# Centring the rows of two layers on DVE, in a four-layer graph kernel on eight cores

## The chip, the cores and the metric

The kernel runs as one program on the 8 cores of one Trainium2 chip. Each core takes 8 of the 64 graphs, and the cores exchange nothing. The metric is the device time of the slowest core in microseconds, the median of the runs shown. A core has TensorE (PE, matrix products), DVE (VectorE), ACT (ScalarE), POOL (GpSimd) and SP (SyncE, which here issues the DMAs); they run at the same time, each through its own list of instructions, and wait for one another by semaphores.

## What is computed

For each graph there are rows x (128x256), an adjacency matrix adj (128x128, about a quarter of it nonzero) and a mask. Four times, x becomes x + layer(h), where h = max(layernorm(x), 0), the layernorm having no gain and no offset:

```python
h = jnp.maximum(_layernorm(x), 0.0)     # (x - mean) / sqrt(var + 1e-5)
# layer 0: q, k = split(h @ Wqk); v = h @ Wv
#          w = sum(q * (adj @ (k * mask))) / 16; out = softmax(w * mask, over the rows) * v
# layer 1: q, k, v = h @ Wq + bq, ...; p = adj * exp(q @ k.T); out = (p / rowsum(p)) @ v
# layer 2: s = (h @ w) @ a; A = s_i + s_j; A = exp(leaky(8 * tanh(A / 8))) * adj
#          out = (A / rowsum(A) * rowsum(adj)) @ h @ w
# layer 3: H = (adj != 0); conv(x, W) = Dn * (H @ (Be * (H.T @ (x @ W)))) + b
#          out = conv(layernorm(relu(conv(h, W1))) * gamma + beta, W2) + h
```

## The kernel before

A core's 8 graphs are worked on as 4 pairs (g = 0 to 3; b is the graph within a pair). Rows lie on the 128 partitions. A step is a small piece of one layer for one pair, such as `turn1.2` (the transposes of layer 1 for pair 2). Each engine runs through its own list of steps, written out in `ORDER`; it is a fixed order, so an engine that waits for a step holds back all that is behind it. The loads are issued by SP in an order of their own, written out as code (lines 259 to 278). All inputs fit into the core's memory, so no load waits for a buffer.

Products are made of three terms from rounded parts: a value is split into a high part (ACT, steps `hi...`) and the rest (DVE or POOL, steps `lo...`), and TensorE multiplies high by low, low by high, high by high.

The layernorm of layer l for pair g goes thus:

- `stats` (line 596) and `aggr` (line 603), on DVE: mean and variance of each row.
- `eps` (line 609), on DVE: variance plus 1e-5. Then `rstd` (line 309), on POOL: its power -1/2.
- Layers 0, 2 and 3: `neg` (line 615), on DVE: minus the mean. Then `norm` (line 431), on ACT: max(x - mean, 0), one instruction for each graph. The factor rstd is applied later, by `gathered0`, `soft`, `s2`, `y2`, `scaleR` and `scaleH`.
- Layer 1: `shift1` on DVE and `norm1` on ACT (line 423), with the factor in it.
- `turn` (line 851), on TensorE: the transpose of H. `hi` on ACT (line 441) and `lo` on DVE (line 628) split it.

The start, in the order of TensorE's list: `m0` (product of the first weight block, wqk0), `turn0.0`, `gather0.0` (masked adjacency by H, line 974), `vecs` and `m1` (both from the second weight block, wqk1), and then `project0_a.0`, the first of the large products. That needs the low parts of m0 and wv0 (`lo_m0` on DVE, `lo_wv0` on POOL, line 303). `masked` on POOL (line 368) makes the masked adjacency from adjT and rstd. `has` and `binv` on DVE (lines 762 to 769) count the nonzero elements.

The softmax over the rows in layer 0: `turn_w` on TensorE, `wrow` on DVE (line 737), `exp0` on ACT, `prow` on DVE (line 746), `turn_soft` on TensorE (line 989), `soft` and `x1` on DVE.

Layer 2: `s2`, TensorE's `turn_s`, ACT's `tanh2`, DVE's `leaky` (line 811), ACT's `exp2`, DVE's `a2` (line 815), TensorE's `average2`, DVE's `x3`.

The end of layer 3, for each graph: `second_a` or `second_b` and `turn_sq` on TensorE, `var_h` on DVE (lines 644 to 651), `rstd_h` on POOL (line 392), `z` on DVE (line 657), `scatter` on TensorE (line 905), `out` on DVE (line 662). Then SP stores the pair.

## Time and profile before

| | |
|---|---|
| median of 3 runs | 106.33 us (106.16 to 106.65) |
| profiled execution | 105.61 us |
| its span, slowest core (core 3) | 103.5 us |
| spans of the 8 cores | 102.4 to 103.5 us |
| busy: PE, DVE, ACT, POOL | 97.0, 83.1, 72.5, 69.7 us |

The span goes from a core's first instruction to its last; the profiled execution's time holds some 2 us more around it. A busy time is the time in which an engine has an instruction in work. Instructions of one engine overlap a little, so a pair of them takes less than twice one.

### The profile page before, as it was taken

To read this page: it belongs to the slowest core of one execution; us is meant where nothing else is said; L and a number is where in the kernel's file an instruction comes from. 1 tells how busy PE (TensorE), PEld (TensorE's weight loads), DVE (VectorE), ACT (ScalarE), POOL (GpSimd) and SP (SyncE) were. 2 spreads that over 40 slices of the span, in tenths; PEclk is the share of its full clock that TensorE was granted. 3 is DMA by queue.
4 is the path that set the end of the run, shared out by engine and by line. 5 is a ranking of instruction groups with operands and counts; after the bars stand their busy time and mean duration, and the time that the engine had idled before them with its cause. 6 is when DMAs were issued, how large, how long until landed. Compare 5 with 4: busy or idle time off the path is not lost.

```text
span 103.5 us, 2262 instructions; the slowest of 8 cores (102.4 to 103.5 us)
## 1 busy us (share of the span) xinstructions
PE 97.0 (94%) x656; PEld 87.8 (85%) x656; DVE 83.1 (80%) x385; ACT 72.5 (70%) x181; POOL 69.7 (67%) x91
## 2 busy tenths in 40 slices
...
GB/s 35 289 226 238 322 341 186 274 160 24 0 0 3 0 3 0 10 0 0 0 0 6 0 0 0 0 0 3 6 0 3 0 0 0 6 0 13 89 101 203
DMA packets 3583, 6.57 MB, mean 64 GB/s; under 512 B 498, under 2 KB 1778, under 8 KB 3572
## 3 DMA queue, kind: packets, MB, share of 16 engines
...
q8 instruction: 5, 0.08, 0.3%
...
HBM read 5.39 MB, written 1.05 MB: 62 GB/s over the span
## 4 chain that ended last, share of the span: by engine, by line
PE 76%; DVE 9%; DMA 8%; issue 2%; SPq 2%; DVEq 0%
PE psum L855 68%; DMA raw<-in_wqk_dram 8%; PE psum L851 7%; DVE XA L662 1%; DVE H L657 1%; DVE XA L796 1%; DVE wrow L746 1%; PE psum L989 1%; DVE stats L596 1%; DVE hT L730 0%; DVE var L648 0%; DVE hT L645 0%; DVE m_lo L672 0%; SPq L257 0%; SPq L262 0%
## 5 line engine op out<-in xcount | busy, mean ns | idle before, releaser
L309 POOL TENSOR_TENSOR rstd<-var,minus_half 128x2 f32<-128x2 f32 x16 | 11.5, 723 | 12.4 <-DVE var L609 12.2
L628 DVE TENSOR_TENSOR hT_lo<-psum,hT_hi 128x512 fp32r<-128x512 f32 x16 | 10.8, 676 | 2.4 <-ACT hT_hi L580 2.3
L431 ACT ACTIVATE H<-XA,nmr 128x256 f32<-128x256 f32 x16 | 7.2, 500 | 6.9 <-DVE nmr L615 6.9
L441 ACT ACTIVATE hT_hi<-psum 128x512 fp32r<-128x512 f32 x12 | 7.2, 598 | 4.6 <-PE psum L851 4.6
L855 PE MATMUL psum<-pw_lo,hidden_hi 128*128 128x258 f32 x32 | 9.6, 300 | 0.1
L855 PE MATMUL psum<-hT_lo,pw_hi 128*128 128x256 f32 x32 | 9.5, 298 | 0.0
L855 PE MATMUL psum<-pw_hi,hidden_lo 128*128 128x258 f32 x32 | 9.1, 283 | 0.0
L855 PE MATMUL psum<-pw_hi,hidden_hi 128*128 128x258 f32 x32 | 9.0, 282 | 0.0
L855 PE MATMUL psum<-hT_hi,pw_lo 128*128 128x256 f32 x32 | 9.0, 280 | 0.0
L855 PE MATMUL psum<-hT_hi,pw_hi 128*128 128x256 f32 x32 | 8.9, 279 | 0.0
L855 PE MATMUL psum<-vy,eb 128*128 128x257 f32 x32 | 8.6, 390 | 0.1
L851 PE MATMUL psum<-ident,H 128*128 128x128 f32 x48 | 7.3, 275 | 0.0
L855 PE MATMUL psum<-mv_lo,hT_hi 128*128 128x512 f32 x16 | 7.0, 438 | 0.1
L471 ACT ACTIVATE hidden_hi<-psum,cols 128x256 fp32r<-128x256 f32 x16 | 6.7, 483 | 0.0
L460 ACT ACTIVATE raw<-psum,cols 128x256 f32<-128x256 f32 x16 | 6.7, 486 | 0.1
L636 DVE TENSOR_TENSOR hidden_lo<-raw,hidden_hi 128x512 fp32r<-128x512 f32 x8 | 6.1, 760 | 0.7 <-ACT raw L460 0.5
L851 PEld LDWEIGHTS psum<-ident,H 128*128 128x128 f32 x48 | 5.6, 140 | 1.3 <-issue 0.5
L313 POOL TENSOR_TENSOR hT<-hT_hi,hT_lo 128x512 f32<-128x512 f32 x4 | 5.3, 1332 | 1.9 <-DVE hT_lo L628 1.9
L596 DVE BATCH_NORM_STATS2 stats<-XA 128x6 f32<-128x256 f32 x14 | 5.2, 415 | 1.7 <-DMA XA<-in_x_dram 1.6
L399 POOL TENSOR_TENSOR xb<-XB,rows 128x512 f32<-128x512 f32 x4 | 5.3, 1316 | 1.9 <-DVE XB L753 1.9
L855 PEld LDWEIGHTS psum<-pw_lo,hidden_hi 128*128 128x128 f32 x32 | 6.0, 189 | 0.4 <-issue 0.3
L855 PE MATMUL psum<-mv_hi,hT_hi 128*128 128x512 f32 x16 | 6.3, 395 | 0.0
...
## 6 DMA issues: line engine op xcount, KB each, us to landing
...
```

The lines of the kernel that those rows point to most:

```text
L309: gp.tensor_tensor(rstd[g][:, :], var[g][:, :], minus_half[:, :], ALU.pow).then_inc(s_ln[g], 1)
L313: gp.tensor_tensor(hT[g][:, :, :, :], hT_hi[g][:, :, :, :].bitcast(F32), hT_lo[g][:, :, :, :].bitcast(F32), ALU.add).then_inc(s_full, 1)
L399: gp.tensor_tensor(xb[g][:, :, :], XB[g][:, :, :], wide(bv_bc), ALU.add).then_inc(s_xv, 1)
L431: last = sc.activation(H[g][:, b, :], X[l][g][:, b, :], ACT.Relu, bias=nmr[g][:, b:b + 1])
L441: sc.activation(hT_hi[g][:, :, :, :], quarters(g, A), ACT.Copy).then_inc(s_hi[l], 1)
L460: last = sc.activation(hidden[g][:, k, :, :], src[:, i, :, :], ACT.Relu, bias=b1_col[:, k:k + 1])
L471: last = sc.activation(hidden_hi[g % 2][:, k, :, :], src[:, i, :, :], ACT.Relu, bias=b1_col[:, k:k + 1])
L596: last = v.bn_stats(stats[g][:, b, :], src[:, b, :])
L628: v.tensor_tensor(hT_lo[g][:, :, :, :].rearrange("p c b n -> p (c b n)"), flat(g, A), hT_hi[g][:, :, :, :].bitcast(F32).rearrange("p c b n ...
L636: v.tensor_tensor(hidden_lo[g % 2][:, half, :, :], hidden[g][:, half, :, :], hidden_hi[g % 2][:, half, :, :].bitcast(F32), ALU.subtract).t ...
L851: return nc.tensor.transpose(dst, src, ident[:, :])
L855: last = mm(dst, a, b, start=(i == 0), stop=(i == len(terms) - 1))
```

## The change

On DVE, a new `centre` makes max(x - mean, 0) in one `tensor_scalar` for each graph, for layers 0 and 2. Its steps are called `norm0` and `norm2`, stand in DVE's list, and are gone from ACT's. The steps `neg0` and `neg2` are gone. Layer 3 keeps `neg3` and ACT's `norm3`, layer 1 is as it was. `binv` takes the maximum for each graph in an instruction of its own instead of both in one. SP's loads now come from a list as well, in another order. All four other lists are ordered anew. In the diff, the old lists are left out; they stand above.

```diff
--- before.py
+++ after.py
@@ -20,56 +20,56 @@
 ORDER = {
+    "sync": """
+        wqk0 x_b x_a wqk1 adjT.0 cols wv0 x.1 x.2 adjT.1 mask_rows x.3 adjT.2 w2 rows wv1 adjT.3 w32 w31 adj
+    """,
     "tensor": """
...
+        m0 turn0.0 m1 gather0.0 vecs project0_a.0 turn0.1 gather0.1 project0_b.0 project0_a.1 turn_w.0
+        project0_b.1 turn0.2 turn0.3 turn_soft.0 gather0.2 gather0.3 turn_w.1 project0_b.2 project0_a.2
+        turn_soft.1 gram.0 project0_a.3 turn_w.2 turn1.0 gram.1 project0_b.3 turn_soft.2 mix1.0 turn_w.3
+        turn1.1 values1a.0 values1b.0 scores1.0 turn_soft.3 mix1.1 average1.0 gram.2 values1a.1 turn1.2
+        values1b.1 bw2 scores1.1 mix1.2 values1a.2 turn2.0 average1.1 values1b.2 turn1.3 scores1.2 hidden2.0
+        gram.3 average1.2 turn_s.0 mix1.3 turn2.1 values1a.3 average2.0 values1b.3 scores1.3 turn2.2 turn_D.0
+        hidden2.1 average1.3 turn_s.1 hidden2.2 gather.0 turn_s.2 average2.1 turn2.3 first_0.0 first_1.0
+        turn_D.1 hidden2.3 average2.2 turn_s.3 second_b.0 gather.1 second_a.0 turn_D.2 average2.3 first_1.1
+        gather.2 turn_sq.0 first_0.1 turn_D.3 first_1.2 first_0.2 gather.3 second_a.1 second_b.1 first_0.3
+        turn_sq.1 scatter_a.0 first_1.3 scatter_b.0 second_a.2 turn_sq.2 second_b.2 second_a.3 turn_sq.3
+        second_b.3 scatter_a.1 scatter_b.1 scatter_b.2 scatter_a.2 scatter_a.3 scatter_b.3
     """,
     "vector": """
...
+        stats0.0 aggr0.0 norm0.0 eps0.0 has.0 binv.0 lo0.0 lo_m0 stats0.1 aggr0.1 eps0.1 stats0.2 norm0.1
+        aggr0.2 lo_m1 eps0.2 stats0.3 lo0.1 has.1 aggr0.3 w0_a.0 w0_b.0 norm0.2 norm0.3 binv.1 wrow.0 eps0.3
+        wa prow.0 out_vecs w0_b.1 soft.0 w0_a.1 x1.0 lo0.2 stats1.0 wrow.1 aggr1.0 eps1.0 lo0.3 prow.1 w0_b.2
+        shift1.0 soft.1 w0_a.2 x1.1 has.2 stats1.1 wrow.2 aggr1.1 eps1.1 lo1.0 prow.2 shift1.1 w0_a.3 soft.2
+        w0_b.3 x1.2 has.3 stats1.2 wrow.3 aggr1.2 lo1.1 prow.3 eps1.2 deg.0 binv.2 soft.3 p1.0 binv.3 shift1.2
+        x1.3 x2.0 stats1.3 stats2.0 lo1.2 aggr2.0 aggr1.3 norm2.0 eps2.0 eps1.3 asum shift1.3 p1.1 out_bw2
+        x2.1 lo2.0 stats2.1 lo1.3 p1.2 deg.1 aggr2.1 s2.0 norm2.1 x2.2 leaky.0 stats2.2 a2.0 aggr2.2 norm2.2
+        eps2.1 lo2.1 x3.0 stats3.0 aggr3.0 eps3.0 p1.3 neg3.0 scaleG.0 s2.1 lo2.2 eps2.2 x2.3 leaky.1 stats2.3
+        s2.2 a2.1 aggr2.3 norm2.3 lo3.0 eps2.3 leaky.2 x3.1 lo2.3 stats3.1 a2.2 aggr3.1 lo_h_0.0 eps3.1 neg3.1
+        scaleG.1 s2.3 lo_h_1.0 x3.2 leaky.3 stats3.2 deg.2 aggr3.2 a2.3 eps3.2 neg3.2 lo3.1 scaleG.2 deg.3
+        x3.3 stats3.3 aggr3.3 neg3.3 lo3.2 eps3.3 lo_h_1.1 var_h_a.0 scaleG.3 var_h_b.0 lo_h_0.1 lo3.3 z_b.0
+        z_a.0 lo_h_0.2 lo_h_1.2 var_h_a.1 var_h_b.1 lo_h_0.3 out_a.0 out_b.0 lo_h_1.3 z_a.1 var_h_a.2 z_b.1
+        var_h_b.2 z_a.2 var_h_a.3 z_b.2 var_h_b.3 out_a.1 z_a.3 out_b.1 z_b.3 out_a.2 out_b.2 out_a.3 out_b.3
     """,
     "scalar": """
...
+        hi_m0 hi0.0 hi_wv0 gathered0.0 hi_m1 hi0.1 gathered0.1 exp0.0 hi0.2 hi_wv1 hi0.3 gathered0.2 exp0.1
+        gathered0.3 norm1.0 hi1.0 exp0.2 gram_out.0 norm1.1 u1.0 hi1.1 gram_out.1 exp0.3 hi_w2 exp1.0 v1.0
+        u1.1 norm1.2 gram_out.2 hi1.2 exp1.1 v1.1 u1.2 norm1.3 hi2.0 hi_w31 hi1.3 exp1.2 v1.2 gram_out.3
+        tanh2.0 y2.0 exp2.0 u1.3 hi2.1 hi_w32 exp1.3 v1.3 hi2.2 norm3.0 scaleR.0 tanh2.1 y2.1 exp2.1 scaleH.0
+        hi3.0 tanh2.2 hi2.3 y2.2 exp2.2 hi_h_0.0 relu_0.0 relu_1.0 hi_h_1.0 norm3.1 scaleR.1 tanh2.3 y2.3
+        scaleH.1 exp2.3 hi3.1 square_1.0 square_0.0 norm3.2 scaleR.2 scaleH.2 relu_1.1 hi3.2 hi_h_1.1 norm3.3
+        hi_h_0.1 relu_0.1 scaleR.3 square_0.1 relu_1.2 square_1.1 hi3.3 relu_0.2 hi_h_0.2 hi_h_1.2 square_0.2
+        square_1.2 relu_0.3 hi_h_0.3 square_0.3 relu_1.3 hi_h_1.3 square_1.3 scaleH.3
     """,
     "gpsimd": """
...
+        rstd0.0 masked.0 bqk lo_wv0 rstd0.1 masked.1 scaled.0 rstd0.2 masked.2 rstd0.3 masked.3 scaled.1
+        lo_wv1 xv.0 rstd1.0 beta rstd1.1 full1.0 gamma rstd1.2 scaled.2 full1.1 xv.1 xv.2 rstd1.3 scaled.3
+        rstd2.0 full1.2 lo_w2 xv.3 full1.3 rstd2.1 lo_w31 rstd3.0 xb.0 rstd2.2 rstd2.3 lo_w32 rstd3.1 xb.1
+        xb.2 rstd3.2 sqsum.0 xbh.0 xbh.1 rstd3.3 xb.3 rstd_h_b.0 xbh.2 rstd_h_a.0 sqsum.1 sqsum.2 rstd_h_b.1
+        rstd_h_a.1 sqsum.3 rstd_h_a.2 rstd_h_b.2 xbh.3 rstd_h_a.3 rstd_h_b.3
     """,
 }
 LN = (0, 4, 9, 13)
-SHIFTED = {0: 1, 2: 2, 3: 3}
 WARM_UPS = 9
@@ -250,32 +250,37 @@
 
         @block.sync
         def _(sp):
-            def x_pair(g):
-                sp.dma_start(XA[g][:, :, :], x[g]).then_inc(s_x[g], 16)
-
-            def adjT_pair(g):
-                sp.dma_start(adjT[g][:, :, :], adjT_in[g]).then_inc(s_adjT[g], 16)
-
-            sp.dma_start(raw[0][:, :], wqk0_in).then_inc(s_wqk0, 16)
-            sp.dma_start(XA[0][:, 0, :], x[0][:, 0, :]).then_inc(s_x[0], 16)
-            sp.dma_start(XA[0][:, 1, :], x[0][:, 1, :]).then_inc(s_x0b, 16)
-            sp.dma_start(cols[:, :], cols_in).then_inc(s_cols, 16)
-            adjT_pair(0)
-            sp.dma_start(raw[1][:, :], wqk1_in).then_inc(s_wqk1, 16)
-            sp.dma_start(wv0[:, :, :], wv0_in).then_inc(s_wv0, 16)
-            x_pair(1)
-            adjT_pair(1)
-            x_pair(2)
-            adjT_pair(2)
-            sp.dma_start(mask_rows[:, :, :], mask_rows_in).then_inc(s_mrows, 16)
-            x_pair(3)
-            adjT_pair(3)
-            sp.dma_start(wv1[:, :, 0:D], wv1_in).then_inc(s_wv1, 16)
-            sp.dma_start(rows[:, :], rows_in.broadcast_to([P, rows_in.shape[1]])).then_inc(s_rows, 16)
-            sp.dma_start(w2[:, :, 0:D], w2_in).then_inc(s_w2, 16)
-            sp.dma_start(adj[:, :, :, :], adj_in).then_inc(s_adj, 16)
-            sp.dma_start(raw[3][:, :], w32_in.rearrange("p k d -> p (k d)")).then_inc(s_w32, 16)
-            sp.dma_start(raw[2][:, :], w31_in.rearrange("p c h -> p (c h)")).then_inc(s_w31, 16)
+            for step, g in program("sync"):
+                if step == "x" and g > 0:
+                    sp.dma_start(XA[g][:, :, :], x[g]).then_inc(s_x[g], 16)
+                if step == "x_a":
+                    sp.dma_start(XA[0][:, 0, :], x[0][:, 0, :]).then_inc(s_x[0], 16)
+                if step == "x_b":
+                    sp.dma_start(XA[0][:, 1, :], x[0][:, 1, :]).then_inc(s_x0b, 16)
+                if step == "adjT":
+                    sp.dma_start(adjT[g][:, :, :], adjT_in[g]).then_inc(s_adjT[g], 16)
+                if step == "cols":
+                    sp.dma_start(cols[:, :], cols_in).then_inc(s_cols, 16)
+                if step == "wqk0":
+                    sp.dma_start(raw[0][:, :], wqk0_in).then_inc(s_wqk0, 16)
+                if step == "wqk1":
+                    sp.dma_start(raw[1][:, :], wqk1_in).then_inc(s_wqk1, 16)
+                if step == "wv0":
+                    sp.dma_start(wv0[:, :, :], wv0_in).then_inc(s_wv0, 16)
...
             for g in range(NG):
                 for b in range(PAIR):
                     sp.wait_ge(s_out[b], g + 1)
@@ -426,7 +431,7 @@
 
             def centre(l, g):
 
-                act.wait_ge(s_neg[g], SHIFTED[l])
+                act.wait_ge(s_neg[g], 1)
                 for b in range(PAIR):
                     last = sc.activation(H[g][:, b, :], X[l][g][:, b, :], ACT.Relu, bias=nmr[g][:, b:b + 1])
                 last.then_inc(s_h[l], 1)
@@ -563,9 +568,8 @@
                     sc.activation(ea[g][:, :, :], eb[g][:, :, :], ACT.Exp, scale=8.0).then_inc(s_e2, 1)
                 if step == "norm1":
                     normalise(g)
-                for l in SHIFTED:
-                    if step == f"norm{l}":
-                        centre(l, g)
+                if step == "norm3":
+                    centre(3, g)
                 if step == "scaleR":
                     act.wait_ge(s_GD, g + 1)
                     act.wait_ge(s_ln[g], LN[3] + 4)
@@ -614,6 +618,12 @@
                 for b in range(PAIR):
                     last = v.tensor_scalar(nmr[g][:, b:b + 1], mv[g][:, b, 0:1], -1.0, None, ALU.mult)
                 last.then_inc(s_neg[g], 1)
+
+            def centre(l, g):
+                dve.wait_ge(s_ln[g], LN[l] + 2)
+                for b in range(PAIR):
+                    last = v.tensor_scalar(H[g][:, b, :], X[l][g][:, b, :], mv[g][:, b, 0:1], 0.0, ALU.subtract, ALU.max)
+                last.then_inc(s_h[l], 1)
 
             def shift_of(g):
                 dve.wait_ge(s_ln[g], LN[1] + 4)
@@ -704,8 +714,10 @@
                         aggregate(l, g)
                     if step == f"eps{l}":
                         variance_of(l, g)
-                    if step == f"neg{l}":
-                        minus_mean_of(l, g)
+                    if step == f"norm{l}":
+                        centre(l, g)
+                if step == "neg3":
+                    minus_mean_of(3, g)
                 if step == "shift1":
                     shift_of(g)
                 if step == "asum":
@@ -764,7 +776,9 @@
                     last.then_inc(s_has, 1)
                 if step == "binv":
                     dve.wait_ge(s_has, g + 1)
-                    v.tensor_scalar(cnt1[g][:, :], cnt[g][:, :], 1.0, None, ALU.max).then_inc(s_binv, 1)
+                    for b in range(PAIR):
+                        last = v.tensor_scalar(cnt1[g][:, b:b + 1], cnt[g][:, b:b + 1], 1.0, None, ALU.max)
+                    last.then_inc(s_binv, 1)
                     dve.wait_ge(s_binv, 2 * g + 1)
                     v.reciprocal(binv[g][:, :], cnt1[g][:, :]).then_inc(s_binv, 1)
                 if step == "deg":
```

## Rows read from the trace of the kernel before

**Rows 1.** The page, part 1: busy us (share of the span) xinstructions.

```profile
PE 97.0 (94%) x656; PEld 87.8 (85%) x656; DVE 83.1 (80%) x385; ACT 72.5 (70%) x181; POOL 69.7 (67%) x91
```

**Rows 2.** Busy time by stage: stretch, its length, each engine's busy us, clock, DMA.

```profile
21.80:60.00 38.20, 38.11 (x267) 34.77 (x267) 36.11 (x168) 30.10 (x77) 32.06 (x30) 1.00 0.02 8
60.00:95.60 35.60, 35.35 (x279) 33.93 (x278) 30.28 (x130) 32.78 (x85) 24.91 (x25) 1.00 0.01 1
```

**Rows 3.** Timeline, start: start us, us, engine, line, operation [idle before <-releaser].

```profile
8.87 1.10 PE L855 MATMUL psum<-H,adm 128*128 128x256 f32 x4 [0.46 <-POOL adm L368]
10.89 1.05 PE L855 MATMUL psum<-cols,raw 128*128 128x1 f32 x8 [0.92 <-DMA raw<-in_wqk_dram]
11.53 0.63 ACT L415 ACTIVATE mv_hi<-wv 128x512 fp32r<-128x512 f32 x1 [2.00 <-DMA wv<-in_wv_dram]
12.03 1.98 PE L855 MATMUL psum<-raw 128*128 128x257 f32 x8
12.24 1.27 POOL L303 TENSOR_TENSOR mv_lo<-wv,mv_hi 128x512 fp32r<-128x512 f32 x1 [3.52 <-ACT mv_hi L415]
13.66 0.58 PE L855 MATMUL psum<-mv_lo,hT_hi 128*128 128x512 f32 x1
```

**Rows 4.** Timeline of core 1: its head and the first large product.

```profile
core 1 of [0, 1, 2, 3, 4, 5, 6, 7], span 102.5 us
...
12.79 0.58 PE L855 MATMUL psum<-mv_lo,hT_hi 128*128 128x512 f32 x1
```

**Rows 5.** Timeline of TensorE about `average2.1`.

```profile
61.99 1.05 PE L855 MATMUL psum<-Gr,H 128*128 128x128 f32 x8
63.14 0.70 PE L855 MATMUL psum<-vy,eb 128*128 128x257 f32 x2
```

**Rows 6.** The chain that ended last: start us, us, what.

```profile
21.03 0.73 DVE wrow L746
...
21.80 0.22 PE psum L989
...
62.54 0.08 DVE mv L603
...
62.78 0.32 DVE eb L815
```

**Rows 7.** Timeline of the tail, DVE and POOL.

```profile
97.17 0.48 DVE L657 SCALAR_TENSOR_TENSOR H<-psum,rstd_h,bw 128x256 f32<-128x256 f32 x1
...
98.44 0.55 POOL L392 TENSOR_TENSOR rstd_h<-var,minus_half 128x1 f32<-128x1 f32 x1 [0.66 <-DVE var L651]
98.60 0.90 DVE L657 SCALAR_TENSOR_TENSOR H<-psum,rstd_h,bw 128x256 f32<-128x256 f32 x2
...
99.42 1.41 DVE L662 TENSOR_TENSOR XA<-psum,xb 128x256 f32<-128x256 f32 x4
```

**Rows 8.** Groups by line, ACT: busy us, mean ns of one, idle before.

```profile
L431 ACT ACTIVATE H<-XA,nmr 128x256 f32<-128x256 f32 x16 | 7.2, 500 | 6.9 <-DVE nmr L615 6.9
```

**Rows 9.** Groups by line, DVE.

```profile
L826 DVE SCALAR_TENSOR_TENSOR XB<-psum,ratio,XA 128x256 f32<-128x256 f32 x8 | 3.5, 479 | 0.1
...
L615 DVE TENSOR_SCALAR nmr<-mv 128x1 f32<-128x1 f32 x24 | 2.5, 145 | 0.0
...
L822 DVE TENSOR_SCALAR ratio<-asum,inv 128x1 f32<-128x1 f32 x8 | 1.3, 209 | 0.3 <-DVE inv L818 0.2
```

**Rows 10.** Line 746's instructions: duration ns min/median/max, first and last start.

```profile
L746 DVE TENSOR_SCALAR wrow<-erow,einv x4: 274/274/717, 21.0 to 36.5; 2x128 f32<-2x128 f32 x4
```

**Rows 11.** Timeline about `binv.2`, POOL and DVE.

```profile
36.64 0.74 POOL L359 TENSOR_TENSOR raw<-raw 128x256 f32<-128x256 f32 x1
36.71 0.69 DVE L767 TENSOR_SCALAR cnt<-cnt 128x2 f32<-128x2 f32 x1
```

**Rows 12.** Busy time in two more stretches, as rows 2.

```profile
45.00:60.00 15.00, 15.00 (x116) 14.29 (x114) 14.61 (x61) 13.07 (x36) 13.35 (x13) 1.00 0.00 1
80.00:85.00 5.00, 5.00 (x44) 4.97 (x43) 2.73 (x11) 5.00 (x14) 5.00 (x5) 1.00 0.00 0
```

**Rows 13.** Timeline of POOL, one long operation.

```profile
47.67 2.41 POOL L303 TENSOR_TENSOR pw_lo<-raw,pw_hi 128x1024 fp32r<-128x1024 f32 x1
```

More of the change, by code:

```diff
@@ L22 @@
 ORDER = {
+    "sync": """
+        wqk0 x_b x_a wqk1 adjT.0 cols wv0 x.1 x.2 adjT.1 mask_rows x.3 adjT.2 w2 rows wv1 adjT.3 w32 w31 adj
+    """,
     "tensor": """
-        m0 turn0.0 gather0.0 vecs m1 project0_a.0 turn0.1 gather0.1 project0_b.0 project0_a.1 turn_w.0
-        project0_b.1 turn0.2 turn_soft.0 gather0.2 turn0.3 gather0.3 turn_w.1 project0_a.2 project0_b.2
-        turn_soft.1 project0_a.3 turn_w.2 turn1.0 gram.0 project0_b.3 gram.1 turn_soft.2 mix1.0 values1a.0
-        turn1.1 turn_w.3 scores1.0 values1b.0 values1a.1 mix1.1 turn_soft.3 average1.0 gram.2 turn1.2
@@ L28 @@
-        scores1.1 values1b.1 bw2 mix1.2 turn2.0 values1a.2 average1.1 scores1.2 values1b.2 turn1.3 hidden2.0
-        gram.3 turn_s.0 average1.2 turn2.1 mix1.3 values1a.3 average2.0 scores1.3 values1b.3 turn2.2 turn_D.0
-        hidden2.1 average1.3 turn_s.1 hidden2.2 gather.0 average2.1 turn_s.2 turn2.3 first_0.0 first_1.0
-        turn_D.1 hidden2.3 average2.2 turn_s.3 second_b.0 turn_D.2 gather.1 second_a.0 average2.3 first_1.1
-        gather.2 turn_sq.0 turn_D.3 first_0.1 first_0.2 gather.3 first_1.2 second_b.1 second_a.1 first_0.3
@@ L33 @@
-        turn_sq.1 first_1.3 second_a.2 turn_sq.2 scatter_a.0 scatter_b.0 second_b.2 second_a.3 turn_sq.3
-        scatter_a.1 second_b.3 scatter_b.1 scatter_b.2 scatter_a.2 scatter_a.3 scatter_b.3
+        m0 turn0.0 m1 gather0.0 vecs project0_a.0 turn0.1 gather0.1 project0_b.0 project0_a.1 turn_w.0
+        project0_b.1 turn0.2 turn0.3 turn_soft.0 gather0.2 gather0.3 turn_w.1 project0_b.2 project0_a.2
+        turn_soft.1 gram.0 project0_a.3 turn_w.2 turn1.0 gram.1 project0_b.3 turn_soft.2 mix1.0 turn_w.3
```

42 lines of the change are left out of this document (14 added, 28 removed).

## The prediction, made before the changed kernel was run

> **What bounds the kernel now.** I read the page's busy shares first: TensorE is busy 94% of the span, so the question is where its other 6% lie [rows 1]. The busy times by stage answer it: between 21.8 and 95.6 us TensorE is idle 0.09 + 0.25 us in 73.8 us, while DVE is busy 36.11 of 38.20 us in the first part [rows 2]. The middle is a packed queue on TensorE with DVE close behind; time can only be won at its two ends and in the few places where the packing is loose.
>
> The front end is read in the timeline of the slowest core [rows 3]. TensorE waits for the second weight block until 10.89, runs `vecs` (10.89 to 12.0) and `m1` (from 12.03), and enters the packed part with `project0_a.0` at 13.66. That step also needs the low part of `wv0`: the block has landed by 11.53 (ACT had waited 2.00 us for it), is rounded in 0.63 us, and POOL's subtraction of 1.27 us from 12.24 ends at 13.51. So two chains, one from wqk1 and one from wv0, arrive within 0.15 us of each other. How much the front end counts is shown by another core: core 1 starts the same matmul at 12.79 and ends its span 1.0 us before core 3 [rows 4]: 102.5 - 12.79 = 89.7 and 103.5 - 13.66 = 89.8. Whatever moves that start moves the end one to one.
>
> In the middle, one loose place: TensorE issues eight 128x128 products from 61.99 and the next only at 63.14, and a product of that form waits for `a2.1` on DVE [rows 5]; the chain of waits has DVE there, with the aggregates of `aggr2.3` (62.54 to 62.78) directly before the multiplication that is awaited [rows 6].
>
> In the tail, DVE works almost without a gap from `z_b.2` at 97.17 to the four last outputs at 99.42 to 100.83; POOL's last reciprocal root runs from 98.44 and `z_a.3`, `z_b.3` from 98.60 [rows 7].
>
> **The change, part by part.**
>
> *Norm moved to DVE.* Eight pairs leave ACT at 0.500 us an instruction [rows 8], 16 x 0.5 = 8 us less queueing overlap. On DVE eight pairs of negative means go; an instruction is 0.145 us [rows 9] and a pair takes 0.21. What comes is `tensor_scalar`, 128x256, SBUF to SBUF, with a per-partition operand. No row has it, so it is bounded. Upper end: `scalar_tensor_tensor` of the same size, 0.479 each [rows 9], some 0.88 a pair. Lower end: the 2x128 `tensor_scalar` with a pointer takes 0.274 [rows 10] against 0.209 for one element with a pointer [rows 9], so 127 elements cost 0.065, 0.51 ns each; 256 elements make 0.209 + 0.13 = 0.34, a pair about 0.61 with the overlap of neighbours. I take 0.61, since it is the same operation. Net on DVE: 8 x (0.61 - 0.21) = +3.2 us, or 8 x (0.88 - 0.21) = +5.4 at the upper end. Of this four pairs fall into layer 0 and four into layer 2.
>
> *Does it meet POOL?* The same kind of instruction (one SBUF source, even length) once took 0.69 for two elements, ending with POOL's 0.74 us addition beside it [rows 11], where a single element takes 0.145 [rows 9]; the 2x128 one took 0.717 once against a median of 0.274 [rows 10]. So such an instruction can be held until a POOL tensor operation ends. The Trainium skill says so as a rule (SBUF — State Buffer, section "SBUF: two separate sides"): DVE in a two-port mode and GpSimd take an exclusive lock on a shared port pair, and the loser blocks for the whole instruction. By that rule the new instructions would be the most exposed in the kernel; this is a rival below. Against it speaks the new order: `eps2.0`, `eps2.1` and `eps2.3` stand behind `norm2.0`, `norm2.1` and `norm2.3`, and POOL's list has `rstd1.3`/`rstd2.x` next, which waits for exactly those eps steps. POOL is parked while the norms run. In layer 0, `norm0.0`, `norm0.2` and `norm0.3` are covered the same way; `norm0.1` can meet `masked.1`. I book 0 for it, upper end 0.6. The split of `binv` into single elements takes away its case of about 0.5 us.
>
> *Loads and the start of TensorE's list.* wqk1 is issued one place behind x instead of behind cols and adjT.0: two issue slots, 0.94 us earlier, and 140 KB fewer ahead. I expect it 0.7 us earlier (bounds 0.4 and 1.3). But `m1` now precedes `gather0.0`, which before ran in the wait. From wqk1 on, TensorE must do m1 (1.63), gather (1.0 to 1.1, as from 8.87) and vecs (1.1), 3.7 us, where before it was 2.8. 10.89 - 0.7 + 3.7 = 13.9 against 13.66. The wv0 chain is unchanged (same bytes ahead, `masked.0` and `bqk` before it on POOL end near 11.3), so an earlier wqk1 cannot bring the start below 13.5. adjT.0 comes later, and `has.0` waits for it with `lo0.0` and `lo_m0` queued behind on DVE; both end about 12.7, before 13.5, so this is hidden; without that cover it would cost what they exceed it by. Term: +0.15 (bounds 0 and +0.5). `turn0.0` comes earlier, but waits for nothing that matters.
>
> *Order around `turn_soft.0`.* TensorE can run the step only when the multiplication of 0.73 us from 21.03 ends [rows 6]. In the new DVE list `norm0.2`, `norm0.3`, `binv.1` and `wa` stand before `prow.0` (1.2 + 0.4 + 0.75 us), `lo_m1` has gone ahead; TensorE's list has `turn0.3` (0.45) as further cover, and the 0.45 us that the 2x128 multiplication lost to POOL may go. Term +0.1 (bounds -0.4 and +0.8).
>
> *Layers 1 and 2.* `a2.1` now stands ahead of `aggr2.3`: 0.24 us off the chain that TensorE waits for [rows 6]. H of layer 2 no longer goes through ACT's queue (ACT lost 6.9 us waiting for means [rows 8]; with POOL's and TensorE's lists that gives some slack). Term -0.4 (bounds -1.0 and +1.2, the latter rival C).
>
> *Tail.* `scatter_a.1` stands behind `second_b.3`, so the last big product ends about 0.3 us earlier, and `z_a.2` (0.45 [rows 7]) has left the stretch between turn_sq.3 and the end, with `var_h_b.3` next after `z_b.2`. POOL's last root then starts about 0.4 us earlier, and so do the last z and the four outputs. Term -0.45 (bounds -0.7 and 0).
>
> Sum: +0.15 + 0.1 - 0.4 - 0.45 = -0.6 us. The profiled execution took 105.61 us (span 103.5 and 2.1 around it) and would take 105.0; the median shown is 106.33, 0.7 above it, so in the median 105.7.
>
> **The rivals.**
>
> A, the forecast: 105.7, own range 104.7 to 105.8 (the upper end is where it can be told from no change). For it: the tail is a DVE queue of which one piece is taken out, and the middle has a queue on both neighbours.
>
> B, no measurable change: the front end loses what the tail wins (+0.5 and -0.45), TensorE stays packed between. 106.33 - 0.1 = 106.2. For it: 0.34 us of idle in 73.8 [rows 2] leave little to win; less than 0.5% (0.53 us) can hardly be told from no change in this kernel.
>
> C, slower, DVE becomes the bound in layer 2. From 45 to 60 us DVE is idle 0.40 of 15 us [rows 12]. Three norm pairs there are +1.2, so 0.8 too much, 1.6 with the upper price. The place is TensorE's `average1`/`average2` and `turn2` steps; it decides once DVE's lag exceeds what the lists put between the producer and TensorE's step. 106.33 + 1.2 (between the two) + 0.15 + 0.1 - 0.45 - 0.3 = 107.0. Against it: DVE has 2.27 us idle from 80 to 85 [rows 12], and a lag that TensorE doesn't feel is paid back there.
>
> D, slower, the norms are held by POOL. POOL's long operations in this stretch take up to 2.41 us [rows 13]. If two of the layer 2 pairs and one of layer 0 meet one halfway, that is 3 x 0.5 to 1.0 on a DVE without reserve, on top of part of C: 107.6.
>
> **How the numbers follow.** Chances: A 0.48, B 0.28, C 0.16, D 0.08. The range goes from 104.7 (106.33 - 0.6, with the middle at -1.0 instead of -0.4, the tail at -0.7 instead of -0.45 and the start at 0) to 107.1 (C). Faster by over 0.5%: 0.48; within: 0.29 (B and the edges); slower: 0.23 (C and D).
>
> **What would show it.** `norm` rows on DVE of 0.34 us each (0.48 would be the upper price; rows over 0.7 are holds, D). The start of `project0_a.0` on the slowest core at 13.5 to 14.0. TensorE idle between 21.8 and 95.6 no more than 0.5 us (C if 1 us or more, with DVE as releaser in 45 to 65). ACT busy about 65 instead of 72.5 us, DVE about 86 instead of 83.1. From the last `second_b.3` to the end 0.3 to 0.5 us less. Wrong would be a start after 14.3, or a norm row far above 0.48.

## The result, and the profile after

The changed kernel is slower: 107.18 us (median of 20 runs, 105.89 to 108.34) against 105.73 us for the kernel before in the same set (20 runs). The ratio is 1.0104, 95% interval 1.0079 to 1.0129. I had forecast 105.7 us, 0.6% faster, with 104.7 to 107.1 as the range. The medians of this document hold all executions, while a ratio leaves out those in which one die's cores were over 1% longer at a lower granted clock, or the time was over 1.5% above the kernel's fastest. The profiled execution took 105.89 us, with spans of 103.3 to 104.1 us. The sign was wrong; the chance that I gave to "slower" was 0.23.

Below, besides the ratio (which is about the slowest of eight cores), I use the median span over all cores and executions of a kernel, since it moves less from run to run. It is 102.7 to 102.8 us for the kernel before in each of the four sets in which it was run beside an experiment, and 104.0 for the changed one: +1.2 us.

The page of the changed kernel, busy us (share of the span) xinstructions, beside [rows 1]:

```profile
PE 95.2 (92%) x656; PEld 86.5 (83%) x656; DVE 86.7 (83%) x389; ACT 65.3 (63%) x165; POOL 69.5 (67%) x91
```

DVE and ACT came out as forecast (about 86 and 65). The busy times by stage, with the columns of [rows 2]:

```profile
21.80:60.00 38.20, 36.23 (x252) 32.38 (x251) 36.60 (x164) 25.16 (x65) 29.30 (x31) 1.00 0.02 7
60.00:95.60 35.60, 35.60 (x287) 34.55 (x286) 32.07 (x137) 33.52 (x88) 28.00 (x27) 1.00 0.02 9
```

TensorE is idle 1.97 us in the first stage, where it was idle 0.09 [rows 2]; the second stage is full. So the loss lies between 21.8 and 60 us. TensorE's waits (line, what for: us in total, times, longest) say for whom:

```profile
PE psum L865 <- DVE H L625: 2.5, 1, 2.5
PE psum L1003 <- DVE wrow L758: 1.0, 1, 1.0
PE psum L924 <- POOL ones L294: 1.0, 1, 1.0
PE psum L869 <- DVE eb L803: 0.7, 1, 0.7
```

The wait of 2.5 us is for the first norm at the start (TensorE goes on at 9.13 us), the third is for the warm-up's operand; both lie ahead of the packed part. The second and the fourth are new. The timeline of DVE and POOL at the second one (start us, us, engine, line, operation):

```profile
30.84 0.69 DVE L638 TENSOR_TENSOR hT_lo<-psum,hT_hi 128x512 fp32r<-128x512 f32 x1
...
30.98 0.70 POOL L314 TENSOR_TENSOR rstd<-var,minus_half 128x2 f32<-128x2 f32 x1 [0.43 <-DVE var L613]
...
31.62 1.36 DVE L758 TENSOR_SCALAR wrow<-erow,einv 2x128 f32<-2x128 f32 x1
...
31.64 1.26 POOL L318 TENSOR_TENSOR hT<-hT_hi,hT_lo 128x512 f32<-128x512 f32 x1
...
33.04 0.22 PE L1003 MATMUL psum<-ident,wrow 2*128 2x2 f32 x1 [1.03 <-DVE wrow L758]
```

`prow.2`, 2x128 elements, takes 1.36 us instead of 0.274 [rows 10]. It ends at 32.98, 0.08 us after POOL's `full1.0` (31.64 + 1.26 = 32.90). Both start 0.02 us apart, and not by chance: `full1.0` (full value of a rounded operand from its two parts) waits for `lo1.0`, and in the new DVE list `prow.2` is the step directly behind `lo1.0`. What sets the hundredths is the step before: `eps1.1`, directly ahead of `lo1.0`, releases POOL's `rstd1.1`, and that takes as long (0.70 us) as `lo1.0` (0.69), so that `full1.0` follows just when `prow.2` does. The same again 20 us later, with `p1.2` directly behind `lo1.3`, and `full1.3`, which `lo1.3` releases:

```profile
51.18 1.27 POOL L318 TENSOR_TENSOR hT<-hT_hi,hT_lo 128x512 f32<-128x512 f32 x1 [0.28 <-DVE hT_lo L638]
...
51.23 1.51 DVE L803 TENSOR_TENSOR eb<-ea,adjT 128x256 f32<-128x256 f32 x1
...
52.79 0.92 PE L869 MATMUL psum<-vy,eb 128*128 128x257 f32 x3 [0.72 <-DVE eb L803]
```

In the old DVE list, `prow.2` stood ahead of `lo1.0`, and `p1.2`, `neg2.1`, `eps2.1`, `s2.0` ahead of `lo1.3`. All eight cores show both holds: `prow.2` takes 1.35 to 1.37 us on them and `p1.2` 1.50 to 1.51. There are shorter holds besides (`p1.0` 0.68 us, later `lo_h` steps 0.9 to 1.2); TensorE shows no wait for these. The norms themselves, the ones I had worried about, are not held at all in this kernel:

```profile
L625 DVE TENSOR_SCALAR H<-XA,mv x16: 317/348/355, 8.4 to 65.3; 128x256 f32<-128x256 f32 x16
```

### The profile page after: what moved, and what is told of

Read it like the earlier page. It is cut to its first block, busy times and chain, and to the rows that moved or that the text cites. A ratio compares the mean times of both kernels' runs of the same rounds, so it can differ in the third digit from the quotient of the medians.

```text
span 104.1 us, 2250 instructions; the slowest of 8 cores (103.3 to 104.1 us)
## 1 busy us (share of the span) xinstructions
PE 95.2 (92%) x656; PEld 86.5 (83%) x656; DVE 86.7 (83%) x389; ACT 65.3 (63%) x165; POOL 69.5 (67%) x91
## 4 chain that ended last, share of the span: by engine, by line
PE 77%; DVE 9%; DMA 8%; issue 1%; SPq 1%; ACT 1%; DVEq 0%; ACTq 0%
PE psum L869 69%; DMA raw<-in_wqk_dram 8%; PE psum L865 7%; DVE XA L672 1%; DVE eb L803 1%; DVE wrow L758 1%; DVE H L667 1%; DVE hT_lo L638 1%; PE psum L1003 1%; DVE stats L600 1%; DVE XB L765 1%; SPq L257 0%; DVE hT L742 0%; SPq L259 0%; ACT ea L546 0%
## 5 line engine op out<-in xcount | busy, mean ns | idle before, releaser
L869 PEld LDWEIGHTS psum<-vy,eb 128*128 128x128 f32 x32 | 5.5, 190 | 1.7 <-DVE eb L803 1.1
L730 DVE BATCH_NORM_STATS2 stats<-XA 128x6 f32<-128x256 f32 x1 | 0.4, 428 | 7.3 <-DMA XA<-in_x_dram 7.3
L869 PE MATMUL psum<-mv_hi,hT_lo 128*128 128x512 f32 x16 | 6.3, 391 | 0.0
L869 PEld LDWEIGHTS psum<-hT_lo,pw_hi 128*128 128x128 f32 x32 | 6.0, 188 | 0.2 <-issue 0.2
```

The lines of the kernel that those rows point to most:

```text
L869: last = mm(dst, a, b, start=(i == 0), stop=(i == len(terms) - 1))
```

## The experiments

Theory H: the two holds make the kernel slower, and without them the change would be about what was forecast. Rival C: DVE is the bound, since norms were added to it. Rival N: the norm's own way is at fault (held, or too dear). Ratios are to the kernel before, run in the same set.

**prow in two pieces.** I thought that an odd length would take `prow` out of the form that can be held.

```diff
-v.tensor_scalar(wrow[g][:, :], erow[g][:, :], einv[g][:, :], None, ALU.mult).then_inc(s_prow, 1)
+v.tensor_scalar(wrow[g][:, 0:P - 1], erow[g][:, 0:P - 1], einv[g][:, :], None, ALU.mult)
+v.tensor_scalar(wrow[g][:, P - 1:P], erow[g][:, P - 1:P], einv[g][:, :], None, ALU.mult).then_inc(s_prow, 1)
```

> The changed kernel, with prow's multiplication (2x128, 274 ns when not held, 1.36 us once, beside POOL's full1.0) made as two instructions of 127 and 1 element, so that none has an even length. Theory P (the DVE instruction is held by POOL's tensor operation because it reads and writes through two ports): the 1.36 us row becomes about 0.34 + 0.2 us, TensorE's wait of 1.03 us before turn_soft.2 falls under 0.3, total 0.6 to 1.0 us less than the changed kernel. Rival Q (the hold is only DVE being late, load and not port): the row stays long or the wait stays, total within 0.2 us of the changed kernel, or worse by the added instructions.

Measured: 109.34 us, ratio 1.0257 (1.0194 to 1.032), median core span 105.75. The row of the first piece:

```profile
L758 DVE TENSOR_SCALAR wrow<-erow,einv x4: 273/275/1358, 23.9 to 39.6; 2x127 f32<-2x127 f32 x4
```

127 elements take the same 273 ns as 128, and are held as before (1.358 us). The expectation missed: an odd length does not change the form. (The Trainium skill, VectorE: DVE Perf Modes, section "What auto-detection actually checks", gives the condition as outermost non-unit dimensions both even or equal; here source and destination are equal, so this run agrees with it.) The run says nothing against H, as the hold was never taken away. It is 1.75 us longer in the core span than the changed kernel. Some of that is a third hold, on `lo_h_1.0` (1.60 us, TensorE waits 1.1 us for it), which three later runs show too; the rest is open.

**One guard: POOL's full1.3 after p1.2.** The guard moves POOL, not DVE.

```diff
 def full(l, g):
     pool.wait_ge(s_lo[l], g + 1)
+    if g == 3:
+        pool.wait_ge(s_p1, 3)
```

> The changed kernel, in which POOL's full1.3 also waits until DVE's p1.2 is done (both are released by lo1.3; p1.2 took 1.51 us instead of 0.41 beside it). No work is changed. Theory P: p1.2 takes 0.4 us, TensorE's wait of 0.72 us before average1.2 goes, total 0.5 to 0.8 us less than the changed kernel; full1.3 starts 0.5 us later, which scores1.3 does not feel. Rival Q: p1.2 stays above 1 us, or TensorE waits for scores1.3 instead, no gain.

Measured: 106.79 us, ratio 1.0117 (1.0085 to 1.0149); the ratio doesn't tell it from the changed kernel, but the median core span is 103.2 (-0.8), and TensorE's idle time from 21.8 to 95.6 falls from 1.97 to 1.39 us. `p1.2` is no longer held; `prow.2` still is (1.37 us). In `p1.2`'s place one norm of pair 1 in layer 2 (`norm2.1`) now meets `full1.3`: 0.66 us instead of 0.348, on all eight cores. The later kernels that have this guard and the norm on DVE show the same.

**Both guards.**

```diff
 def full(l, g):
     pool.wait_ge(s_lo[l], g + 1)
+    if g == 0:
+        pool.wait_ge(s_prow, 6)
+    if g == 3:
+        pool.wait_ge(s_p1, 3)
```

> The changed kernel with the guard of a2 and the like for full1.0, which waits for prow.2. Theory P: both holds go, TensorE's idle time between 21.8 and 95.6 us falls from 1.97 us to about 0.3, total 1.3 to 1.8 us less than the changed kernel, so about 0.3 to 0.7 below the kernel before. Rival Q (DVE's added 3.6 us of work is the cause): TensorE idles elsewhere, total at most 0.5 less than the changed kernel.

Measured: 105.22 us, ratio 0.9967 (0.9925 to 1.0008), median core span 101.95: 2.05 us under the changed kernel and 0.85 under the kernel before. The timeline of this kernel at the two places, POOL now behind DVE:

```profile
32.20 0.27 DVE L762 TENSOR_SCALAR wrow<-erow,einv 2x128 f32<-2x128 f32 x1
...
32.61 1.29 POOL L322 TENSOR_TENSOR hT<-hT_hi,hT_lo 128x512 f32<-128x512 f32 x1 [0.36 <-DVE wrow L762]
...
50.57 0.42 DVE L807 TENSOR_TENSOR eb<-ea,adjT 128x256 f32<-128x256 f32 x1
...
51.14 1.26 POOL L322 TENSOR_TENSOR hT<-hT_hi,hT_lo 128x512 f32<-128x512 f32 x1 [0.95 <-DVE eb L807]
```

And its busy times from 21.8 to 95.6 us:

```profile
21.80:95.60 73.80, 73.46 (x553) 68.90 (x552) 68.50 (x309) 58.89 (x152) 58.95 (x61) 1.00 0.03 10
```

TensorE is idle 0.34 us, just as in the kernel before, although DVE is busy 68.50 us there against 36.11 + 30.28 = 66.39 [rows 2]. That falsifies C: the norms' extra work on DVE is all there, and it doesn't make TensorE wait.

**The norm alone, in the old orders.** The new `norm0` and `norm2` stand where `neg0` and `neg2` stood in the old DVE list; all other lists are the old ones.

```diff
-... neg0.0 ... neg2.0 ...            (vector, old list)
+... norm0.0 ... norm2.0 ...
-norm0.0 ... norm2.0 ...              (scalar, old list)
```

> The kernel before, in all its old orders, with only the norm of layers 0 and 2 moved to DVE at the place of neg. Theory P: the move by itself costs DVE 3.2 us; without new orders some of the sixteen instructions stand beside POOL's additions (lo_w31 at 47.7 to 50.1 and lo_w32 at 55.5 to 57.7) and are held up to 2 us, so it is slower than the kernel before by 1 to 3 us. Theory Q (the move is harmless, the new orders alone cost the time): within 0.5 us of the kernel before.

Measured: 111.72 us, ratio 1.0527 (1.0463 to 1.059), median core span 108.05. Line 629 is the norm here; its row, then two of its pairs in the timeline beside POOL, and TensorE's next matmul:

```profile
L629 DVE TENSOR_SCALAR H<-XA,mv x16: 341/348/1983, 6.4 to 69.1; 128x256 f32<-128x256 f32 x16
...
43.75 1.29 POOL L322 TENSOR_TENSOR hT<-hT_hi,hT_lo 128x512 f32<-128x512 f32 x1 [1.26 <-DVE hT_lo L642]
44.25 1.21 DVE L629 TENSOR_SCALAR H<-XA,mv 128x256 f32<-128x256 f32 x2
...
57.69 2.20 POOL L312 TENSOR_TENSOR pw_lo<-raw,pw_hi 128x1024 fp32r<-128x1024 f32 x1
58.06 2.25 DVE L629 TENSOR_SCALAR H<-XA,mv 128x256 f32<-128x256 f32 x2
...
60.36 0.66 PE L867 MATMUL psum<-ident,H 128*128 128x128 f32 x4 [0.97 <-DVE H L629]
```

So rival N is a real danger: a pair of 0.61 us becomes 1.21 and 2.25 us beside POOL, and a single norm lasts up to 1.983. In the changed kernel no norm is held, as the prediction had argued from its order. The holds explain 0.6 + 1.6 us of the 5.3 lost; beside them TensorE waits for other late steps of DVE (`s` 0.9 us, `XB` 0.8, H of other pairs), and the whole sum I did not take apart.

**prow in a form that isn't held.** `prow` gets an accumulated output that nobody uses; the form that does this is a little slower and, as I supposed, not one that can be held.

```diff
-v.tensor_scalar(wrow[g][:, :], erow[g][:, :], einv[g][:, :], None, ALU.mult).then_inc(s_prow, 1)
+v.tensor_scalar(wrow[g][:, :], erow[g][:, :], einv[g][:, :], 0.0, ALU.mult, ALU.add,
+                accum_out=psumrow[g][:, :]).then_inc(s_prow, 1)
```

> The changed kernel, with prow's multiplication in the form that also sums its row (accum_out): same 2x128 source, same place, same POOL neighbour full1.0, but one element per cycle, as `has` has it (0.28 us for 128 elements, never held in any trace so far). Theory P (only an instruction that uses both ports is held): the row takes 0.34 + 0.08 us even beside full1.0, TensorE's wait before turn_soft.2 goes, 1.0 to 1.4 us less than the changed kernel (a core's median span 102.6 to 103.0 instead of 104.0). Rival R (any DVE instruction of one SBUF source is held beside POOL): it stays 1.3 us, no gain.

Measured: 107.11 us, ratio 1.015 (1.0086 to 1.0214), median core span 104.4. The mechanism is shown and the gain is missing. The timeline at `prow.2`, then 39 us later (`issue` in a bracket means that the engine waited for nothing that the profile shows):

```profile
32.13 0.34 DVE L758 TENSOR_SCALAR_CACHE_REDUCE wrow<-erow,einv 2x128 f32<-2x128 f32 x1
...
32.15 1.28 POOL L318 TENSOR_TENSOR hT<-hT_hi,hT_lo 128x512 f32<-128x512 f32 x1
...
70.83 0.16 DVE L823 TENSOR_TENSOR s<-psum,rstd 128x2 f32<-128x2 f32 x1
...
71.04 1.27 POOL L407 TENSOR_TENSOR xb<-XB,rows 128x512 f32<-128x512 f32 x1
...
71.26 1.60 DVE L646 TENSOR_TENSOR hidden_lo<-raw,hidden_hi 128x512 fp32r<-128x512 f32 x1 [0.27 <-issue]
...
73.00 0.36 PE L870 MATMUL psum<-pw_lo,hidden_hi 128*128 128x258 f32 x1 [1.13 <-DVE hidden_lo L646]
```

Again both start within 0.02 us, and now DVE takes 0.34 us in full parallel to POOL's 1.28, with POOL's step left where it was; TensorE's wait for `prow.2` is gone. But `lo_h_1.0`, 0.69 us in the changed kernel and there started just before POOL's `xb.1`, now starts behind it and is held for 0.92. The same place in the changed kernel:

```profile
71.16 0.16 DVE L822 TENSOR_TENSOR s<-psum,rstd 128x2 f32<-128x2 f32 x1
71.24 0.69 DVE L646 TENSOR_TENSOR hidden_lo<-raw,hidden_hi 128x512 fp32r<-128x512 f32 x1
71.46 1.62 POOL L407 TENSOR_TENSOR xb<-XB,rows 128x512 f32<-128x512 f32 x1
```

It looks as if the hold taken away had shifted the phase of DVE against POOL. The traces say otherwise: `xb.1` starts 0.21 to 0.32 us behind DVE's step `s` in both kernels. What is new is a pause of DVE of 0.27 us between `s` and `lo_h_1.0`, in which it waits for nothing that the profile shows. All eight cores of all five kernels with an altered `prow` have it (0.27 to 0.30 us), the one in two pieces too, in which no hold was taken away. No core of the changed kernel has it, and none of the kernels with only guards, swapped steps or old loads, although these did lose their holds. What the altered ones share is one DVE instruction more for each pair (the second piece, or the reading of the accumulator). Why they pause at this place stays open. So TensorE wins 1.03 us at `prow.2` and waits 1.13 at `lo_h_1.0`; the other 0.3 us of the median core span I did not find.

**One guard and the one-port prow.**

```diff
-v.tensor_scalar(wrow[g][:, :], erow[g][:, :], einv[g][:, :], None, ALU.mult).then_inc(s_prow, 1)
+v.tensor_scalar(wrow[g][:, :], erow[g][:, :], einv[g][:, :], 0.0, ALU.mult, ALU.add,
+                accum_out=psumrow[g][:, :]).then_inc(s_prow, 1)
 def full(l, g):
     pool.wait_ge(s_lo[l], g + 1)
+    if g == 3:
+        pool.wait_ge(s_p1, 3)
```

> The changed kernel with c1's prow for all pairs and the guard of full1.3 behind p1.2: meant as the best version. Theory P: as a3 or 0.1 to 0.4 us faster, since the hold of 0.37 us on prow.3 goes too and full1.0 is not delayed; a core's median span 101.6 to 102.0 us.

Measured: 106.50 us, ratio 1.0074 (1.0027 to 1.012), median core span 103.8. Both old holds are gone, and the new one on `lo_h_1.0` stands (1.58 us at 70.56, TensorE waits 1.1 us for it). H as I had put it, "no holds, no loss", didn't come out here, because the place of the third hold wasn't in it.

**The third hold: two guards against it.** Both start from the kernel of the run before. In the first, POOL's `xb.1` waits for `lo_h_0.0`; in the second, since that was the wrong half, for `lo_h_1.0`.

```diff
 if step == "xb":
     pool.wait_ge(s_X[3], g + 1)
+    if g == 1:
+        pool.wait_ge(s_hid_lo[0], 1)
```

```diff
-        pool.wait_ge(s_hid_lo[0], 1)
+        pool.wait_ge(s_hid_lo[1], 1)
```

> The kernel with the one-port prow and the guard on full1.3, with one guard more: POOL's xb.1 waits until DVE's lo_h_0.0 is done. Theory M (ending one hold moved DVE's phase so that lo_h_0.0 fell beside xb.1, and that new hold of 0.92 us took the gain): lo_h_0.0 is unheld (0.7 us), TensorE no longer waits 1 us for it, and the median span of a core falls from 103.8 to 102.6 to 103.2. Rival: the lost time of that kernel is the dearer prow form or something else; the span stays at 103.6 or more although the hold is gone.

> As d2_one_port_two_guards, but POOL's xb.1 waits for lo_h_1.0 instead of lo_h_0.0: in that run lo_h_0.0 had long been done (68.99 to 69.64) and the held instruction (70.78, 1.60 us, beside POOL's xb from 70.56) was lo_h_1.0, so the guard was on the wrong step. Theory M (this new hold takes the gain): lo_h_1.0 is at 0.65 to 0.7 us, TensorE's wait of 1.1 us for it goes, and the median span of a core falls from 103.6 to 102.5 to 103.0, about where both guards or the swapped lists are. Rival: POOL's xb.1, 0.9 us later, meets DVE's next instruction or TensorE waits elsewhere; span at 103.4 or more.

Measured: with the wrong half 106.66 us, ratio 1.0033 (0.9993 to 1.0072), median core span 103.6, and the hold stands. With the right one 105.50 us, ratio 0.9951 (0.9906 to 0.9995), median core span 102.7. The timeline of first the wrong, then the right guard:

```profile
70.56 1.27 POOL L411 TENSOR_TENSOR xb<-XB,rows 128x512 f32<-128x512 f32 x1
...
70.78 1.60 DVE L650 TENSOR_TENSOR hidden_lo<-raw,hidden_hi 128x512 fp32r<-128x512 f32 x1 [0.27 <-issue]
...
72.53 0.36 PE L874 MATMUL psum<-pw_lo,hidden_hi 128*128 128x258 f32 x1 [1.13 <-DVE hidden_lo L650]
```

```profile
71.01 0.69 DVE L650 TENSOR_TENSOR hidden_lo<-raw,hidden_hi 128x512 fp32r<-128x512 f32 x1 [0.28 <-issue]
...
71.85 2.71 POOL L411 TENSOR_TENSOR xb<-XB,rows 128x512 f32<-128x512 f32 x2 [0.94 <-DVE hidden_lo L650]
...
71.85 0.36 PE L874 MATMUL psum<-pw_lo,hidden_hi 128*128 128x258 f32 x1 [0.23 <-DVE hidden_lo L650]
```

One wait, moved from one half to the other, is worth 0.9 us of span: what the hold is long. DVE's pause of 0.28 us is still there; `xb.1` now simply waits until `lo_h_1.0` is done. The miss was useful as a control, since the same wait in the wrong place gave nothing that can be told from none.

**Two neighbours swapped in DVE's list, no guard.** If the cause is the order, mending the order alone must do.

```diff
-... eps1.1 lo1.0 prow.2 shift1.1 ... stats2.1 lo1.3 p1.2 deg.1 ...
+... eps1.1 prow.2 lo1.0 shift1.1 ... stats2.1 p1.2 lo1.3 deg.1 ...
```

> The changed kernel with two neighbours swapped in DVE's list and nothing else: prow.2 ahead of lo1.0 and p1.2 ahead of lo1.3, so that the step that releases POOL's full1 no longer stands ahead of a step that can be held by it. No guard. Theory H (the two holds of some 1.1 us each are what makes the changed kernel slower): both rows are unheld (0.28 and 0.42 us), and the median span of a core comes near the guarded version's, 102.0 to 102.6 against some 104.0. What it costs: lo1.0 and lo1.3 start 0.28 and 0.42 us later. Rival R (the guards helped by shifting POOL's work, not by ending the holds; or the swapped steps only meet the next POOL operation): a row is still held or TensorE waits as long for lo1, and the span stays at 103.5 or more.

Measured: 105.66 us, ratio 0.9971 (0.993 to 1.0011), median core span 102.9. The timeline at both places:

```profile
31.79 0.28 DVE L763 TENSOR_SCALAR wrow<-erow,einv 2x128 f32<-2x128 f32 x1
32.00 0.67 DVE L643 TENSOR_TENSOR hT_lo<-psum,hT_hi 128x512 fp32r<-128x512 f32 x1
...
32.75 1.29 POOL L323 TENSOR_TENSOR hT<-hT_hi,hT_lo 128x512 f32<-128x512 f32 x1 [0.63 <-DVE hT_lo L643]
...
50.70 0.43 DVE L808 TENSOR_TENSOR eb<-ea,adjT 128x256 f32<-128x256 f32 x1 [0.71 <-ACT ea L551]
51.04 0.68 DVE L643 TENSOR_TENSOR hT_lo<-psum,hT_hi 128x512 fp32r<-128x512 f32 x1
...
51.80 1.26 POOL L323 TENSOR_TENSOR hT<-hT_hi,hT_lo 128x512 f32<-128x512 f32 x1 [1.50 <-DVE hT_lo L643]
```

Both holds are gone, and with them the loss against the kernel before, but for 0.15 us of span. (`prow.2`, 31.79 to 32.07, lies inside POOL's `rstd1.1` here, 31.37 to 32.11, and isn't held: it was `full1.0` that held it.) The rival (the guards helped by moving POOL's work) falls together with the one-port `prow`, where POOL's step hadn't moved and TensorE's wait went all the same. The span stayed 0.3 us above my bounds (102.0 to 102.6): DVE waits 0.71 us for ACT before `p1.2`, and `lo1.3`, which could have run in that gap, now stands behind it. TensorE's idle time from 21.8 to 95.6 is 0.94 us here, 0.34 with both guards.

**All three guards on the changed kernel.**

```diff
     pool.wait_ge(s_lo[l], g + 1)
+    if g == 0:
+        pool.wait_ge(s_prow, 6)
+    if g == 3:
+        pool.wait_ge(s_p1, 3)
...
     pool.wait_ge(s_X[3], g + 1)
+    if g == 1:
+        pool.wait_ge(s_hid_lo[0], 1)
```

> The kernel with both guards (full1.0 after prow.2, full1.3 after p1.2), with one more: POOL's xb.1 after lo_h_0.0. In the twice guarded kernel lo_h_0.0 was not held, so theory M says no change: median span of a core 101.8 to 102.2, ratio to the kernel before 0.993 to 1.000, and the repetition in this set says how the guarded version stands to the kernel before. Rival: the guard puts POOL's xb.1 and what is behind it late (xb.2, sqsum.0) and costs 0.3 us or more.

Measured: 105.67 us, ratio 0.9973 (0.9936 to 1.0009), median core span 102.2. It confirms the twice guarded kernel in another set (0.9967); the third guard neither costs nor gives.

**The loads.** Both guards, and SP's list in the old order.

```diff
-wqk0 x_b x_a wqk1 adjT.0 cols wv0 x.1 x.2 adjT.1 mask_rows x.3 adjT.2 w2 rows wv1 adjT.3 w32 w31 adj
+wqk0 x_a x_b cols adjT.0 wqk1 wv0 x.1 adjT.1 x.2 adjT.2 mask_rows x.3 adjT.3 wv1 rows w2 adj w32 w31
```

> a3 (changed kernel with both guards) with the loads in the old order: x_a, x_b, cols, adjT.0 ahead of wqk1. Theory L (wqk1 right behind x delays x and costs in waits what its own earlier landing gives): first stats at 4.4 to 6.3 us again instead of 5.9 to 7.9, but m1 ahead of gather0.0 then waits for wqk1 to 10.5, so project0_a.0 starts at 13.6 to 14.2 against 13.5 in the mean, +0.2 to +0.6 us. Rival (the new load order is worth nothing or less): within 0.2 us of a3 or below it.

Measured: 106.34 us, ratio 1.0022 (0.9975 to 1.0069), median core span 102.2 against 101.95 and 102.2 with the new order. TensorE waits 2.8 us for the blocks of Wqk (twice, 1.8 at the longest) instead of 0.5, in a stretch in which it waits less for the first norm (0.3 instead of 1.4). The new order of loads is worth 0.25 us or nothing; its interval overlaps the others'.

**The norms on ACT, with everything else new.** Both guards; `neg0` and `neg2` on DVE where the norms stood, the norms on ACT directly ahead of their `hi` step.

```diff
-... norm0.0 ... norm2.0 ...          (vector)
+... neg0.0 ... neg2.0 ...
-hi_m0 hi0.0 ... hi2.0 ...            (scalar)
+norm0.0 hi_m0 hi0.0 ... norm2.0 hi2.0 ...
```

> a3 with the norm of layers 0 and 2 back on ACT (each directly ahead of its hi step in ACT's list) and neg in norm's place on DVE; all else as a3. Theory N (moving norm to DVE is what the new orders gain from, by a shorter way to the transposes): 1 to 3 us slower than a3. Rival M (the gain of a3 over the kernel before is from the lists, the move is worth nothing, as ACT has room and DVE has not): within 0.5 us of a3, or faster.

Measured: 120.53 us, ratio 1.1337 (1.1238 to 1.1436). TensorE waits 9.8 us for ACT's H, 6 times, up to 2.3 us. I had expected 1 to 3 us over the twice guarded kernel and got 14 us of median core span; the granted clock is down too, to 0.956 on five of the eight cores. That is no fair price of the norm on ACT: directly ahead of `hi` it can start only when it is already wanted. It shows only that the new list of TensorE counts on an H that comes early. What the norm on DVE is worth in orders made for each placement stays open.

## Why the prediction was wrong

- *The start*: forecast 13.9, measured 13.86 on the slowest core. The timeline of the changed kernel, beside the last line of [rows 3]:

```profile
13.86 0.47 PE L869 MATMUL psum<-mv_lo,hT_hi 128*128 128x512 f32 x1
```

  Over the eight cores the mean is 13.35, before 13.31, and the cores lie between 12.6 and 13.9: +0.04 against +0.15 forecast, inside its bounds, and agreement to 0.04 us on the slowest core is partly luck. `m1` starts at 9.97, 0.92 us earlier instead of 0.7, and from there it is 3.89 us instead of 3.7. One statement beside the sum was wrong: that `turn0.0` waits for nothing that matters. TensorE waits 2.54 us for the first norm, and on this core `turn0.0` ends only 0.21 us before `m1` can start.
- *The price of a norm*: forecast 0.34, measured 0.348, none held. The argument for "not held" (the `eps` step that POOL waits for stands behind the norm) held, and the old orders show what it avoided (1.983 us). For `norm2.1` it was luck: POOL's list has `full1.3` before `rstd2.1`, so POOL is not parked there, and the norm comes through unheld only because `p1.2` took the hold. With `p1.2` guarded, that norm is held for 0.31 us.
- *turn_soft and the middle*: here the prediction failed: holds of DVE steps other than the norms were put at nothing without a reason. It gave turn_soft.0 +0.1 and layers 1 and 2 -0.4, and in neither did it ask what else in DVE's new list can be held. "I book 0" was said for the norms only; of `prow` it said that its old loss "may go", and of `p1` nothing. The right question is the one that I had asked of the norms, turned on each holdable step: does the step ahead of it release a POOL operation? In the diff, `lo1.0 prow.2` and `lo1.3 p1.2` stood next to one another, and `full1.0` and `full1.3` next in POOL's list. The price, too, could be had from the kernel before: a POOL operation on 128x512 takes 1.27 us [rows 3], so a step of 0.3 to 0.4 us that meets it at its start loses some 1.0, two of them 2.0, and TensorE had no slack there [rows 2]. What it cost: 104.0 - 101.95 = 2.05 us of span, 0.8 for the second hold and 1.25 for the first.
- *The other half of the middle*: without the two holds the change gains 0.85 us of span (102.8 to 101.95). From the start of the first large product to that of the last one of layer 3 the eight cores take 83.47 us on average before, 83.96 in the changed kernel and 81.97 with both guards: the new orders gain 1.5 us there, where -0.3 was forecast (+0.1 and -0.4), and start and tail give some 0.4 back. The prediction's first step, that TensorE's 0.34 us of idle time leaves little to win in the middle, was therefore wrong as well. The idle time is 0.34 us with both guards too, so it doesn't show what was gained; I did not take that apart.
- *The tail*: forecast -0.45, and it got longer. From the start of the last large product to the end of the span the eight cores take 6.25 us on average before, 6.51 after and 6.47 with both guards. The timeline of the changed kernel, beside [rows 7]:

```profile
98.64 0.15 DVE L661 TENSOR_SCALAR var<-var 128x1 f32<-128x1 f32 x1
98.71 0.41 DVE L672 TENSOR_TENSOR XA<-psum,xb 128x256 f32<-128x256 f32 x1
98.87 0.55 POOL L397 TENSOR_TENSOR rstd_h<-var,minus_half 128x1 f32<-128x1 f32 x1 [0.43 <-DVE var L661]
99.04 0.48 DVE L667 SCALAR_TENSOR_TENSOR H<-psum,rstd_h,bw 128x256 f32<-128x256 f32 x1
99.43 0.41 DVE L672 TENSOR_TENSOR XA<-psum,xb 128x256 f32<-128x256 f32 x1
99.76 0.47 DVE L667 SCALAR_TENSOR_TENSOR H<-psum,rstd_h,bw 128x256 f32<-128x256 f32 x1
100.15 1.40 DVE L672 TENSOR_TENSOR XA<-psum,xb 128x256 f32<-128x256 f32 x4
```

  POOL's last root starts 1.21 us behind the start of the last large product (97.66), before it was 1.27 (98.44 against 97.17): of the 0.4 us that I had booked, next to nothing. And I had overlooked that `out_b.1` (0.41) now stands between `z_a.3` and `z_b.3`, which ran as a pair before.
- *The rivals*: C named the place of the second hold (45 to 65 us, DVE as TensorE's releaser), not of the first and dearer one, and came near the time (0.6% slower, measured 1.0%) by the wrong mechanism; with DVE just as busy and the two holds gone TensorE isn't late. B's sum has a slip: +0.5 and -0.45 give +0.05 and not -0.1. D named the right mechanism, a hold by POOL, with the norms as its victims; it hit two steps that were there before. The two holds had a chance in neither.

None of the mended versions is clearly faster than the kernel before; the nearest to it has 0.9951 (0.9906 to 0.9995). What stays open: the guarded and the swapped kernels are at 0.995 to 0.997 of the kernel before, which is less than the 0.85 us of the typical core (0.8%) would make. The time is that of the slowest core, and in the profiled execution of the kernel with three guards that is core 4, at a mean granted clock of 0.980 and 103.7 us, beside 100.8 to 102.8 on the others. In the kernels with both guards and the plain `prow` (two guards, three guards, old loads) the slowest core had a granted clock under 0.985 in 25 of 36 executions, in the kernel before in 37 of 86, with swapped steps in 3 of 12. That points to the guarded kernels meeting a lower clock more often; no run was made to show it.
